# One block of programs for all stages behind the setup, with semaphore waits in place of the barriers between them

## Chip, cores and metric

One core of one Trainium2 chip. The metric is device time in microseconds, the median of the runs of a kernel; lower is better.

## The reference, cut to what matters

```python
x = x + attn_a(layernorm(x))   # norm, cumprod(cos) per head, FFN 16 -> 512 -> 128, norm
x = x + ffn(layernorm(x))      # top-1 of 8 experts, 128 -> 512 -> 128, gelu
x = x + attn_b(layernorm(x))   # 16 heads of 8, causal, relu(q k) * R_hat, softmax
x = x + ffn(layernorm(x))      # the same experts again

R_hat = (1 + exp(v)) / (1 + exp(v - w * R))        # R = |i - j|, one table per head
scores = where(causal, -inf, relu(q @ k.T) * R_hat[None])
```

x has 16 sequences of 256 tokens of 128 channels, 4,096 tokens in all, in float32.

## The kernel before

The kernel runs eight stages one after the other, each in a `Block` of its own that ends with a barrier of all engines (the projection and the attention share one): setup, attention A with the first logits, first route, first experts, projection and attention B, its output with the second logits, second route, second experts. Tokens lie in 32 tiles of 128 rows. A route sorts the tokens by expert: GpSimd scatters 32 tiles to `slots` in DRAM by indirect DMA. The experts then load 39 slot tiles, multiply on TensorE, and GpSimd stores each result to its token's row, again by indirect DMA; the projection reads these rows back. The first route also builds `table`, R_hat for all heads: exponentials on ScalarE, reciprocal and product on VectorE, a mask by `affine_select` on GpSimd.

Of the kernel before, what the change touches and what calls it, by code (L numbers as in the profile page):

```python
# [13 lines left out]
P = 128  # L14
# [47 lines left out]
def block_a(nc, x, y, t1, t2, xb, w, const, x_here, loads, load_later, routed):  # L62
# [5 lines left out]
    with ExitStack() as stack:  # L68
# [52 lines left out]
        block = stack.enter_context(nc.Block())  # L121
# [271 lines left out]
    return used  # L393


def range_of(first, last):

    return range(first.num, last[-1] + 1)


def number_tokens(nc, routed):

    nc.gpsimd.iota(routed[:, :, 2 * C:ROW], pattern=[[P, NT], [0, 1]], base=0, channel_multiplier=1,
                   allow_small_or_imprecise_dtypes=True)


def route(nc, tag, routed, const, slots_dram, slots_empty, table=None, big_here=None, passed=None):
# [4 lines left out]
    with ExitStack() as stack:  # L412
# [23 lines left out]
        scattered = stack.enter_context(nc.semaphore(tag + "scattered"))  # L436
        dve_step = stack.enter_context(nc.semaphore(tag + "dve_step"))
        if table is not None:
            dist = stack.enter_context(nc.sbuf_tensor("pt_dist", [P, SEQ], FP32))
            minus_w, ev, top = (stack.enter_context(nc.sbuf_tensor("pt_" + n, [P, NH], FP32))  # L440
                                for n in ("minus_w", "ev", "top"))
            grown = stack.enter_context(nc.sbuf_tensor("pt_grown", [P, NH, SEQ], FP32))
            dist_made, dist_ready, grown_made, grown_step, weights, masked = (
                stack.enter_context(nc.semaphore("pt_" + n))
                for n in ("dist_made", "dist_ready", "grown_made", "grown_step", "weights", "masked"))
        block = stack.enter_context(nc.Block())

        @block.vector
        def _(dve):
# [8 lines left out]

# [54 lines left out]
            if table is not None:  # L513
                dve.wait_ge(grown_made, 1 + NH)
                nc.vector.tensor_scalar(top[:, :], ev[:, :], 1.0, float(1.0 / np.sqrt(HD)), ALU.add, ALU.mult)
                nc.vector.tensor_scalar(grown[:, :, :], grown[:, :, :], 1.0, None, ALU.add).then_inc(grown_step, 1)
                dve.wait_ge(grown_step, 1)
                nc.vector.reciprocal(grown[:, :, :], grown[:, :, :]).then_inc(grown_step, 1)
                dve.wait_ge(grown_step, 2)
                nc.vector.tensor_tensor(table[:, :, :], grown[:, :, :],  # L520
                                        top[:, :].unsqueeze(2).broadcast_to((P, NH, SEQ)), ALU.mult).then_inc(weights, 1)

        if table is not None:
            @block.scalar
            def _(act):
                nc.scalar.activation(ev[:, :], const["v"][:, :], ACT.Exp).then_inc(grown_made, 1)
                act.wait_ge(dist_ready, 1)
                for h in range(NH):
                    nc.scalar.activation(grown[:, h, :], dist[:, :], ACT.Exp, bias=const["v"][:, h:h + 1],
                                         scale=minus_w[:, h:h + 1]).then_inc(grown_made, 1)  # L530

            @block.sync
            def _(sp):
                sp.wait_ge(big_here, BIG_LOADS)

        @block.gpsimd
        def _(pool):
            if table is not None:
                nc.gpsimd.iota(dist[:, :], pattern=[[-1, SEQ]], base=P, channel_multiplier=1,
                               allow_small_or_imprecise_dtypes=True).then_inc(dist_made, 1)  # L540
            pool.wait_ge(slots_empty, SLOTS_EMPTY)
            pool.wait_ge(slots_ready, 1)
            for t in range(NT):
                nc.gpsimd.indirect_dma_start(  # L544
                    out=slots_dram[:, :], out_offset=bass.IndirectOffsetOnAxis(ap=const["slot"][:, t:t + 1], axis=0),
                    in_=routed[:, t, :], in_offset=None).then_inc(scattered, 16)
            if table is not None:
                pool.wait_ge(weights, 1)
                nc.gpsimd.affine_select(out=table[:, :, :], in_=table[:, :, :], compare_op=ALU.is_ge, fill=-1.0,
                                        base=P, pattern=[[0, NH], [-1, SEQ]], channel_multiplier=1).then_inc(masked, 1)  # L550
                pool.wait_ge(masked, 1)

                nc.gpsimd.sem_clear(passed)
            pool.wait_ge(scattered, 16 * NT)
# [9 lines left out]
def expert_tiles(nc, tag, w, const, slots_dram, y_dram):  # L564
# [5 lines left out]
    with ExitStack() as stack:  # L570
        xt = stack.enter_context(nc.sbuf_tensor(tag + "xt", [P, U, ROW], FP32))
        up_w = [stack.enter_context(nc.sbuf_tensor(tag + f"up_w{u}", [P, HID], FP32)) for u in range(2)]
        gate = stack.enter_context(nc.sbuf_tensor(tag + "gate", [P, U], FP32))
        number = stack.enter_context(nc.sbuf_tensor(tag + "number", [P, U], U32))
        yt = stack.enter_context(nc.sbuf_tensor(tag + "yt", [P, U, C], FP32))
        xT = stack.enter_context(nc.sbuf_tensor(tag + "xT", [P, 2, P], FP32))
        hidT = stack.enter_context(nc.sbuf_tensor(tag + "hidT", [P, 2, HID], FP32))
# [4 lines left out]
        stored = [stack.enter_context(nc.semaphore(tag + f"stored{u}")) for u in range(U)]  # L582
# [9 lines left out]
        block = stack.enter_context(nc.Block())  # L592
# [32 lines left out]
        @block.sync  # L625
        def _(sp):
            def load_next(i, u):


                sp.wait_ge(y_sbuf, i * U + (u + 1))  # L630
                sp.dma_start(xt[:, u, :], slots_dram[bass.ds(i * (U * P) + (U + u) * P, P), :]).then_inc(loaded[u], 16)

            for u in range(U):
                sp.dma_start(xt[:, u, :], slots_dram[u * P:(u + 1) * P, :]).then_inc(loaded[u], 16)
            with nc.sync.Fori(0, TURNS - 1) as i:
                for u in range(U):
                    load_next(i, u)
            for u in range(SLOT_TILES - TURNS * U):
                load_next(TURNS - 1, u)
# [12 lines left out]
        def _(pool):  # L652
# [15 lines left out]
            for u in range(U):  # L668
                pool.wait_ge(stored[u], 16 * len(range(u, SLOT_TILES, U)))

        @block.vector
        def _(dve):
# [23 lines left out]

            in_steps(nc.vector, ((copy_up_w, 0), (copy_x, 0), (copy_number, 1), (add_x, 2)))

        @block.tensor
        def _(pe):  # L700
# [43 lines left out]
            in_steps(nc.tensor, ((turn_x, 0), (up, 1), (down, 2)), load_experts)  # L744

# [71 lines left out]
def project(nc, block, x, y, const, table, y_rows, outputs_here, v_ones, q_dram, k_dram, places):  # L817
# [4 lines left out]
    with ExitStack() as stack:  # L822
# [27 lines left out]
        def _(pool):  # L850
            nc.gpsimd.memset(v_ones[:, :, HD:HD + 1], 1.0).then_inc(ones_set, 1)
            nc.gpsimd.affine_select(out=places["near_table"][:, :, :], in_=table[:, :, SEQ - P:SEQ],
# [75 lines left out]
        def _(sp):  # L928
            load_outputs(sp, y, y_rows, outputs_here)
# [46 lines left out]
def attend(nc, block, const, v_ones, table, q_dram, k_dram, places, ctx_out):  # L976
# [14 lines left out]
    with ExitStack() as stack:  # L991
# [6 lines left out]
        def sem(name):  # L998
# [16 lines left out]
        bank_blank, ctxT_sbuf, turned_back, rec_done, ctx_done = (sem(n) for n in (  # L1015
            "bank_blank", "ctxT_sbuf", "turned_back", "rec_done", "ctx_done"))
# [220 lines left out]
def attention_out(nc, x, ctx, routed, w, const, logits_bank):  # L1237


    with ExitStack() as stack:  # L1240
# [16 lines left out]
        block = stack.enter_context(nc.Block())  # L1257
# [24 lines left out]
        def _(pool):  # L1282
# [10 lines left out]
            number_tokens(nc, routed)  # L1293
            staged(((add_bo, 0), (power, 1)))

# [17 lines left out]
        def _(pe):  # L1313
            def turn_ctx(c):
                if c >= 2:
                    pe.wait_ge(ctxT_sbuf, c - 1)
# [31 lines left out]
            staged(((turn_ctx, 0), (turn_xn, 4), (out, 1), (logits, 4)))  # L1348

# [7 lines left out]
def program(nc, ins, out):  # L1357
# [6 lines left out]
    with ExitStack() as stack:  # L1364
# [26 lines left out]
        big_here = stack.enter_context(nc.semaphore("big_here"))  # L1391
        view = "p (t c) -> p t c"
        x3 = x[:, :].rearrange(view, c=C)
        with ExitStack() as inner:
# [3 lines left out]
            made = setup(nc, ins, x, blank, w, const, rows, x_here, loads)  # L1398

# [14 lines left out]
            with ExitStack() as scratch:  # L1414
                y, t1, xb = (scratch.enter_context(nc.sbuf_tensor(n, [P, NT * C], FP32)) for n in ("y", "t1", "xb"))
                passed = block_a(nc, x, y, t1, t2, xb, w, const, x_here, loads, load_later, routed)
            route(nc, "r1_", routed, const, slots[0], slots_empty, table, big_here, range_of(made, passed))
        expert_tiles(nc, "e1_", w, const, slots[0], y_dram)
        with ExitStack() as inner:
            def inner_sb(name, shape, dt=FP32):  # L1420
# [12 lines left out]
                          near_made=inner.enter_context(nc.semaphore("near_made")),  # L1433
                          near_table=inner_sb("near_table", [P, NH, P]))
            block = inner.enter_context(nc.Block())
# [3 lines left out]
        with ExitStack() as inner:  # L1439
            const["logits_bank"] = inner.enter_context(nc.psum_tensor("logits_bank2", [P, NT * NE], FP32))  # L1440
            routed = inner.enter_context(nc.sbuf_tensor("routed2", [P, NT, ROW], FP32))
            attention_out(nc, x, t2, routed, w, const, const["logits_bank"])
            route(nc, "r2_", routed, const, slots[1], slots_empty)
        expert_tiles(nc, "e2_", w, const, slots[1], out)
# [87 lines left out]
```

## Time and profile before

| what | us |
|---|---|
| median of 3 runs (lowest, highest) | 792.83 (790.38, 794.24) |
| profiled execution, its own time | 792.59 |
| its span | 790.9 |
| TensorE / VectorE / ScalarE / GpSimd busy | 546.6 / 477.4 / 375.5 / 490.2 |
| first scatter to last, first route | 187.37 to 232.56 |
| first experts' loads to their last store's issue | 239.70 to 326.27 |
| attention B, up to its last division's end | 610.98 |
| second experts' loads to their last store's issue | 700.71 to 785.94 |
| expert stores' landing, median from issue | 2.3 |

An engine is busy while it runs an instruction of work; waits are not counted. In the timeline a row has the start, the duration and the engine; "SPq" rows are DMA transfers being issued by SyncE. A DMA's landing is counted from the start of its issue.

### The profile page before, as it was taken

What the parts mean: (1) busy time and instruction counts of PE and PEld (TensorE: products, weight loads), DVE (VectorE), ACT (ScalarE), POOL (GpSimd) and SP (SyncE); (2) the same over time, 40 slices, a digit from 0 to 9 for tenths busy, and PEclk for the clock granted to TensorE, in tenths of its full rate; (3) what the DMA queues carried; (4) which work ended last, traced back from release to release, by engine and by line L of the source; (5) the groups of instructions that cost most, each with busy time, mean ns of one, the idle gap of its engine ahead of it and who ended that gap; (6) DMA issues with size and microseconds to landing.
All of it is one profiled execution on the core that took longest, in us unless ns stands there. A gap on an engine that the chain in (4) does not pass through costs nothing. (4 is left out here: it accounts for less than half of the span.)

```text
span 790.9 us, 17116 instructions
## 1 busy us (share of the span) xinstructions
PE 546.6 (69%) x5170; PEld 458.3 (58%) x5171; DVE 477.4 (60%) x1725; ACT 375.5 (47%) x677; POOL 490.2 (62%) x497
## 2 busy tenths in 40 slices
PE   0097998830007999367699999999998740049996
PEld 0054655630006999344588888888886730049996
DVE  0468888429923444278688888878784962014442
ACT  1466887434002222146578888887886310012331
POOL 3557787324782655546778788787875716726554
PEclk9995777665557999879699999999999965569998
DMA  9992000001212333238622332323220002223331
GB/s 238 283 296 71 0 2 1 0 0 40 103 70 78 97 96 90 58 98 243 200 94 76 107 94 98 103 82 120 75 67 1 1 1 80 107 77 99 94 95 32
DMA packets 58277, 70.51 MB, mean 89 GB/s; under 512 B 6485, under 2 KB 50778, under 8 KB 55936
## 3 DMA queue, kind: packets, MB, share of 16 engines
q1 hardware_dynamic: 48448, 55.33, 24.3%
q0 software_dynamic: 5568, 12.63, 4.6%
q10 hardware_dynamic: 4224, 2.10, 1.0%
q8 instruction: 17, 0.28, 0.1%
q14 instruction: 20, 0.16, 0.1%
HBM read 38.50 MB, written 30.09 MB: 87 GB/s over the span
## 5 line engine op out<-in xcount | busy, mean ns | idle before, releaser
L1202 POOL TENSOR_TENSOR t_weighted<-t_weighted,t_top 128x1024 f32<-128x1024 f32 x96 | 180.5, 1894 | 41.0 <-DVE t_top L1161 25.2
L1222 ACT ACTIVATE t_probs<-t_turned 128x512 f32<-128x512 f32 x192 | 104.3, 598 | 11.4 <-PE t_turned L1096 11.3
L1096 PE MATMUL t_turned<-ident,t_weighted 128*128 128x128 f32 x768 | 104.1, 280 | 2.4 <-ACT t_probs L1222 2.3
L721 PE MATMUL e_xT_bank<-ident,e_xt 128*128 128x128 f32 x78 | 22.8, 294 | 117.8 <-DMA e_xt<-slots 114.9
L647 ACT ACTIVATE e_hidT<-e_hid_bank 128x512 f32<-128x512 f32 x78 | 46.6, 597 | 114.9 <-PE e_hid_bank L729 114.9
L688 DVE COPY e_up_w<-w 128x512 f32 x78 | 33.4, 428 | 111.4 <-PEq L412 44.0
L544 POOL DMA_INDIRECT slots<-routed,slot x64 | 66.5, 1040 | 46.6 <-DVE slot L498 27.7
L1169 DVE CUSTOM_DVE_ANT_0 t_weighted<-t_score,table 128x256 f32<-128x256 f32 x256 | 92.8, 421 | 2.0 <-PE t_turned L1096 2.0
L1096 PEld LDWEIGHTS t_turned<-ident,t_weighted 128*128 128x128 f32 x768 | 87.3, 143 | 6.0 <-issue 3.9
L729 PE MATMUL e_hid_bank<-e_xT,e_up_w 128*128 128x128 f32 x624 | 87.3, 285 | 0.2
L739 PE MATMUL e_y_bank<-w,e_hidT 128*128 x624 | 82.8, 276 | 0.2
L721 PEld LDWEIGHTS e_xT_bank<-ident,e_xt 128*128 128x128 f32 x78 | 11.5, 147 | 121.1 <-DMA e_xt<-slots 116.4
L729 PEld LDWEIGHTS e_hid_bank<-e_xT,e_up_w 128*128 128x128 f32 x624 | 78.7, 198 | 2.4 <-issue 0.8
L1213 ACT ACTIVATE t_score<-t_score 128x1024 f32<-128x1024 f32 x64 | 64.6, 1009 | 25.1 <-PE t_score L1084 24.4
L739 PEld LDWEIGHTS e_y_bank<-w,e_hidT 128*128 128x128 f32 x624 | 75.9, 192 | 0.6 <-issue 0.6
L647 ACT ACT_TABLE_LOAD x2 | 2.6, 1283 | 108.8 <-PEq L412 108.8
L367 PEld LDWEIGHTS a_ffn_bank<-w2T,a_hT 128*128 128x128 f32 x256 | 45.7, 278 | 12.7 <-issue 9.8
L659 POOL DMA_INDIRECT out<-e_yt,e_number x39 | 39.4, 1010 | 20.6 <-issue 20.6
L659 POOL DMA_INDIRECT expert_out<-e_yt,e_number x39 | 39.8, 1020 | 19.8 <-issue 19.8
L1116 PE MATMUL t_ctxT_bank<-t_probs,values 128*9 128x128 f32 x1536 | 51.5, 275 | 0.2 <-ACT t_probs L1222 0.2
L358 PE MATMUL a_h_bank<-a_qT,w1T 16*128 16x512 f32 x64 | 47.6, 892 | 4.0 <-ACT a_hT L317 2.0
L367 PE MATMUL a_ffn_bank<-w2T,a_hT 128*128 128x128 f32 x256 | 48.6, 370 | 1.2 <-ACT a_hT L317 1.2
(197 smaller groups left out, 1131.2 us busy)
## 6 DMA issues: line engine op xcount, KB each, us to landing
slots<-blank SPq DMA_DIRECT2D x2, 5011.5 KB, 32.7
e_xt<-slots SPq DMA_DIRECT2D x78, 128.5 KB, 2.1
qs<-query_parts SPq DMA_DIRECT2D x48, 192.0 KB
ks<-key_parts SPq DMA_DIRECT2D x48, 192.0 KB
query_parts<-p_split_q SPq DMA_DIRECT2D x16, 192.0 KB, 2.8
key_parts<-p_split_k SPq DMA_DIRECT2D x16, 192.0 KB, 3.6
values<-v_ones SPq DMA_DIRECT2D x16, 144.0 KB, 2.1
x<-in_L_attn_a_x ACTq DMA_DIRECT2D x8, 256.0 KB, 8.4
```

Of the source, the lines that this page charges most:

```text
L367: last = nc.tensor.matmul(ffn_bank[c % 2][:, k * C:(k + 1) * C], hT[:, f, k * P:(k + 1) * P], const["w2T"][:, f, :], start=(f == 0 and k = ...
L544: nc.gpsimd.indirect_dma_start(out=slots_dram[:, :], out_offset=bass.IndirectOffsetOnAxis(ap=const["slot"][:, t:t + 1], axis=0), in_=route ...
L647: nc.scalar.activation(hidT[:, u % 2, :], hid_bank[u % 2][:, :], ACT.Gelu_apprx_tanh).then_inc(hid_sbuf, 1)
L659: nc.gpsimd.indirect_dma_start(out=y_dram[:, :], out_offset=bass.IndirectOffsetOnAxis(ap=number[:, u:u + 1], axis=0), in_=yt[:, u, :], in_ ...
L729: last = nc.tensor.matmul(hid_bank[u % 2][:, k * P:(k + 1) * P], up_w[u % 2][:, k * P:(k + 1) * P], xT[:, u % 2, :], start=True, stop=True)
L739: last = nc.tensor.matmul(y_bank[u % 2][:, 0:C], hidT[:, u % 2, k * P:(k + 1) * P], w["w2"][:, bass.ds(e * (NHC * C) + k * C, C)], start=( ...
L1096: last = nc.tensor.transpose(turned_bank[half][:, j * P:(j + 1) * P], weighted[u % W][:, (half * 4 + j) * P:(half * 4 + j + 1) * P], const ...
L1116: last = nc.tensor.matmul(ctxT_bank[k * GAP:k * GAP + HD + 1, h // PER * P:(h // PER + 1) * P], values[b][:, (j * NH + h) * (HD + 1):(j * ...
L1169: last = nc.vector.tensor_tensor_reduce(out=weighted[u % W][:, own], in0=score_banks[u % 2][:, own], in1=table[:, head + k, SEQ - keys:SEQ ...
L1202: nc.gpsimd.tensor_tensor(view, view, tops[u % W][:, 0:heads].unsqueeze(2).broadcast_to((P, heads, (tile + 1) * P)), ALU.subtract).then_in ...
L1213: nc.scalar.activation(score_banks[u % 2][:, :], score_banks[u % 2][:, :], ACT.Relu).then_inc(relu_done, 1)
L1222: nc.scalar.activation(probs[u % 4][:, half * 512:(half + 1) * 512], turned_bank[half][:, :], ACT.Exp).then_inc(exped, 1)
```

## The change

All stages but the setup go into one block. `project` waits for the stores, `expert_tiles` for the scatter, `route` for the logits, `attention_out` for each chunk of the context. The mask select moves from the first route to the projection, the product from VectorE to ScalarE, the numbering of tokens behind GpSimd's other work, the expert buffers to SBUF's other end.

```diff
 def route(...):
+            dve.wait_ge(logits_psum, NCH)
             step(nc.vector.tensor_tensor(logits[:, :, :], const["logits_bank"]...
...
-                dve.wait_ge(grown_step, 2)
-                nc.vector.tensor_tensor(table[:, :, :], grown[:, :, :],
-                                        top[:, :].unsqueeze(2).broadcast_to((P, NH, SEQ)), ALU.mult).then_inc(weights, 1)
...
-            @block.sync
-            def _(sp):
-                sp.wait_ge(big_here, BIG_LOADS)
+                act.wait_ge(grown_step, 2)
+                for h in range(NH):
+                    last = nc.scalar.activation(table[:, h, :], grown[:, h, :], ACT.Identity, scale=top[:, h:h + 1])
+                last.then_inc(weights, 1)
...
             pool.wait_ge(slots_empty, SLOTS_EMPTY)
+            if numbered is not None:
+                pool.wait_ge(numbered, 1)
             pool.wait_ge(slots_ready, 1)
...
-            if table is not None:
-                pool.wait_ge(weights, 1)
-                nc.gpsimd.affine_select(out=table[:, :, :], in_=table[:, :, :], compare_op=ALU.is_ge, fill=-1.0,
-                                        base=P, pattern=[[0, NH], [-1, SEQ]], channel_multiplier=1).then_inc(masked, 1)
-                pool.wait_ge(masked, 1)
-
+            if passed is not None:
                 nc.gpsimd.sem_clear(passed)
-            pool.wait_ge(scattered, 16 * NT)
 def expert_tiles(...):
-        xt = stack.enter_context(nc.sbuf_tensor(tag + "xt", [P, U, ROW], FP32))
+        xt = stack.enter_context(nc.sbuf_tensor(tag + "xt", [P, U, ROW], FP32, side="right"))
...
-        block = stack.enter_context(nc.Block())
...
+            sp.wait_ge(scattered, 16 * NT)
             for u in range(U):
                 sp.dma_start(xt[:, u, :], slots_dram[u * P:(u + 1) * P, :]).then_inc(loaded[u], 16)
...
-            for u in range(U):
-                pool.wait_ge(stored[u], 16 * len(range(u, SLOT_TILES, U)))
...
+            if big_here is not None:
+                dve.wait_ge(big_here, BIG_LOADS)
+def all_stored(eng, stored):
+    for u in range(WORD):
+        eng.wait_ge(stored[u], 16 * len(range(u, SLOT_TILES, WORD)))
 def project(...):
             nc.gpsimd.memset(v_ones[:, :, HD:HD + 1], 1.0).then_inc(ones_set, 1)
+            pool.wait_ge(places["weights"], 1)
+            nc.gpsimd.affine_select(out=table[:, :, :], in_=table[:, :, :], compare_op=ALU.is_ge, fill=-1.0, base=P,
+                                    pattern=[[0, NH], [-1, SEQ]], channel_multiplier=1).then_inc(places["masked"], 1)
+            pool.wait_ge(places["masked"], 1)
...
+            all_stored(sp, places["stored"])
             load_outputs(sp, y, y_rows, outputs_here)
 def attention_out(...):
-            number_tokens(nc, routed)
             staged(((add_bo, 0), (power, 1)))
+            number_tokens(nc, routed).then_inc(numbered, 1)
...
             def turn_ctx(c):
+                pe.wait_ge(ctx_done, 4 * (c + 1))
```

## Rows read from the trace of the kernel before

**Rows 1.** Timeline of the first route's end: start, duration, engine, line, what.

```profile
231.60 0.96 POOL L544 DMA_INDIRECT slots<-routed,slot  x1 [0.30 <-issue]
232.57 3.72 POOL L549 TENSOR_SCALAR_AFFINE_SELECT table<-table 128x4096 f32<-128x4096 f32 x1
239.70 3.02 SPq L634 DMA_DIRECT2D e_xt<-slots  x6
```

**Rows 2.** Timeline of the first experts' end and of the second route's.

```profile
325.27 1.00 POOL L659 DMA_INDIRECT expert_out<-e_yt,e_number  x1 [0.16 <-issue]
331.19 5.34 SPq L751 DMA_DIRECT2D x<-expert_out  x8
...
695.17 0.96 POOL L544 DMA_INDIRECT slots<-routed,slot  x1 [0.30 <-issue]
700.71 2.73 SPq L634 DMA_DIRECT2D e_xt<-slots  x6
```

**Rows 3.** DMA issues, first route's and second's scatters: median from issue to landing.

```profile
slots<-routed,slot POOLq DMA_INDIRECT x64, 2.6
```

More of the change, by code:

```diff
@@ L59, in end, with block_a @@
         assert self.n == self.per_run
-def block_a(nc, x, y, t1, t2, xb, w, const, x_here, loads, load_later, routed):
+def block_a(nc, block, x, y, t1, t2, xb, w, const, x_here, loads, load_later, routed):
     N = CT * C
@@ L391, in _ @@
             in_steps(((turn_q, 2), (turn_xn, 4), (ffn, 2), (logits_alone, 4)))
-    return used
+    return used, logits_psum
 def range_of(first, last):
@@ L401, in number_tokens, with route @@
 def number_tokens(nc, routed):
-    nc.gpsimd.iota(routed[:, :, 2 * C:ROW], pattern=[[P, NT], [0, 1]], base=0, channel_multiplier=1,
-                   allow_small_or_imprecise_dtypes=True)
-def route(nc, tag, routed, const, slots_dram, slots_empty, table=None, big_here=None, passed=None):
+    return nc.gpsimd.iota(routed[:, :, 2 * C:ROW], pattern=[[P, NT], [0, 1]], base=0, channel_multiplier=1,
+                          allow_small_or_imprecise_dtypes=True)
+def route(nc, block, tag, routed, const, slots_dram, slots_empty, logits_psum, scattered, table=None, weights=None,
+          passed=None, numbered=None):
     with ExitStack() as stack:
@@ L435, in route @@
         slots_ready = stack.enter_context(nc.semaphore(tag + "slots_ready"))
-        scattered = stack.enter_context(nc.semaphore(tag + "scattered"))
         dve_step = stack.enter_context(nc.semaphore(tag + "dve_step"))
@@ L442, in route @@
             grown = stack.enter_context(nc.sbuf_tensor("pt_grown", [P, NH, SEQ], FP32))
-            dist_made, dist_ready, grown_made, grown_step, weights, masked = (
+            dist_made, dist_ready, grown_made, grown_step = (
                 stack.enter_context(nc.semaphore("pt_" + n))
-                for n in ("dist_made", "dist_ready", "grown_made", "grown_step", "weights", "masked"))
-        block = stack.enter_context(nc.Block())
+                for n in ("dist_made", "dist_ready", "grown_made", "grown_step"))
         @block.vector
@@ L561, in _, with expert_tiles @@
             nc.tensor.matmul(pR[:, 1, :], const["ones"][:, :], oh, start=True, stop=True).then_inc(counts_psum, 1)
-def expert_tiles(nc, tag, w, const, slots_dram, y_dram):
+def expert_tiles(nc, block, tag, w, const, slots_dram, y_dram, scattered, stored, big_here=None):
     U = WORD
     with ExitStack() as stack:
-        xt = stack.enter_context(nc.sbuf_tensor(tag + "xt", [P, U, ROW], FP32))
[L572 to L577, printed above, removed]
+        xt = stack.enter_context(nc.sbuf_tensor(tag + "xt", [P, U, ROW], FP32, side="right"))
+        up_w = [stack.enter_context(nc.sbuf_tensor(tag + f"up_w{u}", [P, HID], FP32, side="right")) for u in range(2)]
+        gate = stack.enter_context(nc.sbuf_tensor(tag + "gate", [P, U], FP32, side="right"))
+        number = stack.enter_context(nc.sbuf_tensor(tag + "number", [P, U], U32, side="right"))
+        yt = stack.enter_context(nc.sbuf_tensor(tag + "yt", [P, U, C], FP32, side="right"))
+        xT = stack.enter_context(nc.sbuf_tensor(tag + "xT", [P, 2, P], FP32, side="right"))
+        hidT = stack.enter_context(nc.sbuf_tensor(tag + "hidT", [P, 2, HID], FP32, side="right"))
         xT_bank = [stack.enter_context(nc.psum_tensor(tag + f"xT_bank{b}", [P, 512], FP32)) for b in range(2)]
@@ L581, in expert_tiles @@
         loaded = [stack.enter_context(nc.semaphore(tag + f"loaded{u}")) for u in range(U)]
-        stored = [stack.enter_context(nc.semaphore(tag + f"stored{u}")) for u in range(U)]
         xT_psum = stack.enter_context(nc.semaphore(tag + "xT_psum"))
@@ L591, in expert_tiles @@
         y_sbuf = stack.enter_context(nc.semaphore(tag + "y_sbuf"))
-        block = stack.enter_context(nc.Block())
         TURNS = SLOT_TILES // U
@@ L1014, in attend @@
             "scored", "relu_done", "weighted_done", "topped", "shifted", "turned", "exped", "averaged"))
-        bank_blank, ctxT_sbuf, turned_back, rec_done, ctx_done = (sem(n) for n in (
-            "bank_blank", "ctxT_sbuf", "turned_back", "rec_done", "ctx_done"))
+        bank_blank, ctxT_sbuf, turned_back, rec_done = (sem(n) for n in (
+            "bank_blank", "ctxT_sbuf", "turned_back", "rec_done"))
+        ctx_done = places["ctx_done"]
         def in_steps(eng, stages):
@@ L1234, in _, with attention_out @@
             in_steps(nc.scalar, ((relu, 0), (exp, 4), (keep_ctxT, 5)))
-def attention_out(nc, x, ctx, routed, w, const, logits_bank):
+def attention_out(nc, block, x, ctx, ctx_done, routed, w, const, logits_bank):
     with ExitStack() as stack:
@@ L1256, in attention_out @@
         xn_ready, xnT_psum, xnT_sbuf, logits_psum = sem("xn_ready"), sem("xnT_psum"), sem("xnT_sbuf"), sem("logits")
-        block = stack.enter_context(nc.Block())
+        numbered = sem("numbered")
         @block.vector
@@ L1348, in _ @@
             staged(((turn_ctx, 0), (turn_xn, 4), (out, 1), (logits, 4)))
+    return logits_psum, numbered
 INPUTS = ["L0_attn_a_x", "L0_attn_a_w1", "L0_attn_a_b1", "L0_attn_a_w2", "L0_attn_a_b2", "L0_attn_a_gamma1",
@@ L1391, in program @@
         big_here = stack.enter_context(nc.semaphore("big_here"))
+        scattered = [stack.enter_context(nc.semaphore(f"scattered{n}")) for n in range(2)]
+        stored = [[stack.enter_context(nc.semaphore(f"stored{n}_{u}")) for u in range(WORD)] for n in range(2)]
+        weights = stack.enter_context(nc.semaphore("weights"))
         view = "p (t c) -> p t c"
@@ L1398, in program @@
             made = setup(nc, ins, x, blank, w, const, rows, x_here, loads)
+            block = stack.enter_context(nc.Block())
             def load_later(sp):
@@ L1415, in program @@
                 y, t1, xb = (scratch.enter_context(nc.sbuf_tensor(n, [P, NT * C], FP32)) for n in ("y", "t1", "xb"))
-                passed = block_a(nc, x, y, t1, t2, xb, w, const, x_here, loads, load_later, routed)
-            route(nc, "r1_", routed, const, slots[0], slots_empty, table, big_here, range_of(made, passed))
-        expert_tiles(nc, "e1_", w, const, slots[0], y_dram)
+                passed, logits_psum = block_a(nc, block, x, y, t1, t2, xb, w, const, x_here, loads, load_later, routed)
+            route(nc, block, "r1_", routed, const, slots[0], slots_empty, logits_psum, scattered[0], table, weights,
+                  range_of(made, passed))
+        expert_tiles(nc, block, "e1_", w, const, slots[0], y_dram, scattered[0], stored[0], big_here)
         with ExitStack() as inner:
@@ L1433, in program @@
                           near_made=inner.enter_context(nc.semaphore("near_made")),
+                          masked=inner.enter_context(nc.semaphore("masked")),
+                          ctx_done=inner.enter_context(nc.semaphore("ctx_done")),
+                          weights=weights, stored=stored[0],
                           near_table=inner_sb("near_table", [P, NH, P]))
-            block = inner.enter_context(nc.Block())
             project(nc, block, x, x3, const, table, y_rows, outputs_here, v_ones[:, :].rearrange("p (g d) -> p g d", d=HD + 1),
@@ L1441, in program, with _ @@
             routed = inner.enter_context(nc.sbuf_tensor("routed2", [P, NT, ROW], FP32))
-            attention_out(nc, x, t2, routed, w, const, const["logits_bank"])
-            route(nc, "r2_", routed, const, slots[1], slots_empty)
-        expert_tiles(nc, "e2_", w, const, slots[1], out)
+            logits_psum, numbered = attention_out(nc, block, x, t2, places["ctx_done"], routed, w, const, const["logits_bank"])
+            route(nc, block, "r2_", routed, const, slots[1], slots_empty, logits_psum, scattered[1], numbered=numbered)
+        expert_tiles(nc, block, "e2_", w, const, slots[1], out, scattered[1], stored[1])
+        @block.gpsimd
+        def _(pool):
+            all_stored(pool, stored[1])
 def setup(nc, ins, x, blank, w, const, rows, x_here, loads):
```

## Prediction

> TensorE bounds the attention loop and the two expert stages, which keep their instructions; the change acts on the seams between stages, where every engine waits for a store or a scatter through GpSimd's queue and then for the end of the block.
>
> First route: the last scatter is issued at 231.60 us, the mask select holds GpSimd to 236.29, and the expert loads are issued only at 239.70 [rows 1]. A scatter lands a median 2.6 us after its issue [rows 3], so the data lie ready near 234.2. With the select moved and the loads waiting for the scatter alone, they start near 234.4: minus 5.3.
>
> First experts to projection: the last store is issued at 325.27, landed near 327.6 by its median of 2.3 us, and the loads start at 331.19 [rows 2]. GpSimd meanwhile does the fill (1.0), the select (3.7) and the near table (2.0) from 326.3 to 333.0, so its first power, at 336.09 before, comes near 333.1: minus 3.0. Second route: issue 695.17, landing near 697.8, loads at 700.71 [rows 2, 3]: minus 2.9.
>
> The other seams, without a DMA, cost little: 176.44 to 176.76 and 645.10 to 645.42, together minus 0.5; attention's last division ends at 610.98, and the first turns no longer wait for it and the 0.33 us behind: minus 0.9. The product moved to ScalarE (16 activations of about 0.6 us after the reciprocal's end at 217.1) ends near 227, under the scatter: 0.
>
> Sum minus 12.6 us: 780.3 us, 776 to 787.
>
> Against it: if the waits after a landing are the DMA's own and not the block's, the seams keep them; the select then runs behind the fill from 331.2, pushes the first power to 338, and with loops, 395 us together, 2% longer from another code layout, the kernel takes 798 us.
>
> Chances: faster by over 0.5% 0.92, within 0.5% 0.06, slower 0.02.

## The result and the profile after

The changed kernel takes 781.11 us (median of 4 runs, 779.05 to 783.42) against 793.54 us before (4 runs): a ratio of 0.9846, 95% interval 0.9812 to 0.9879. The profiled executions have spans of 779.6 and 790.9 us.

The timeline of the kernel after at the first route's end (start, duration, engine, line, what) answers to [rows 1]:

```profile
228.65 0.96 POOL L541 DMA_INDIRECT slots<-routed,slot  x1 [0.30 <-issue]
231.32 2.71 SPq L624 DMA_DIRECT2D e_xt<-slots  x6
```

The loads follow the last scatter's issue by 2.67 us, where they took 8.10. The same view behind the first experts, answering to [rows 2]:

```profile
315.38 1.00 POOL L649 DMA_INDIRECT expert_out<-e_yt,e_number  x1 [0.16 <-issue]
316.37 1.04 POOL L847 MEMSET v_ones<- 128x512 f32 x1
317.23 3.76 POOL L849 TENSOR_SCALAR_AFFINE_SELECT table<-table 128x4096 f32<-128x4096 f32 x1
317.64 5.38 SPq L747 DMA_DIRECT2D x<-expert_out  x8
...
321.13 2.00 POOL L852 TENSOR_SCALAR_AFFINE_SELECT near_table<-table 128x2048 f32<-128x2048 f32 x1
...
322.09 1.07 DVE L779 TENSOR_SCALAR p_vare<-p_mv 128x4 f32<-128x4 f32 x1
...
323.24 1.04 POOL L858 TENSOR_TENSOR p_rstd<-p_vare,minus_half 128x4 f32<-128x4 f32 x1
```

The loads come 2.26 us after the last store's issue (5.92 before). GpSimd uses the time of their landing for the mask and the near table. Last, the second route's end and the end of the kernel, with the span in the view's first line:

```profile
681.41 0.96 POOL L541 DMA_INDIRECT slots<-routed,slot  x1 [0.30 <-issue]
684.12 2.73 SPq L624 DMA_DIRECT2D e_xt<-slots  x6
...
core 0 of [0], span 779.6 us
...
767.87 1.00 POOL L649 DMA_INDIRECT out<-e_yt,e_number  x1 [0.16 <-issue]
```

The seam is down from 5.54 to 2.71 us. But the end, from the last store's issue to the span's end, is up to 11.73 us from the 5.96 us of the kernel before:

```profile
core 0 of [0], span 790.9 us
...
784.94 1.00 POOL L659 DMA_INDIRECT out<-e_yt,e_number  x1 [0.16 <-issue]
```

The whole difference of the two spans, by stretches between rows that both traces have:

| stretch | before | after | difference |
|---|---|---|---|
| start to first scatter | 187.37 | 187.35 | -0.02 |
| first route: first scatter's issue to the last's | 44.23 | 41.30 | -2.93 |
| last scatter's issue to first experts' loads | 8.10 | 2.67 | -5.43 |
| first experts, loads to last store's issue | 85.57 | 84.06 | -1.51 |
| last store's issue to projection's first power | 10.82 | 7.86 | -2.96 |
| first power to attention's last division's end | 274.89 | 274.17 | -0.72 |
| from there to the second route's first instruction | 34.44 | 34.25 | -0.19 |
| second route, to the last scatter's issue | 49.75 | 49.75 | 0.00 |
| last scatter's issue to second experts' loads | 5.54 | 2.71 | -2.83 |
| second experts, loads to last store's issue | 84.23 | 83.75 | -0.48 |
| last store's issue to the end | 5.96 | 11.73 | +5.77 |
| sum | 790.9 | 779.6 | -11.3 |

Two entries ask for a cause: the 5.77 us more at the end, and the 2.93 us less in the first route's scatters. And what at a seam is it that took 3 us behind a landing, when the two seams without a DMA took 0.3?

### The profile page after: what moved, and what is told of

Its sections match the earlier page's. It is cut to its first block and busy times, and to the rows that moved or that the text cites. A ratio compares the mean times of both kernels' runs of the same rounds, so it can differ in the third digit from the quotient of the medians.

```text
span 779.6 us, 17067 instructions
## 1 busy us (share of the span) xinstructions
PE 550.6 (71%) x5170; PEld 461.2 (59%) x5171; DVE 474.3 (61%) x1724; ACT 381.4 (49%) x693; POOL 486.8 (62%) x497
## 5 line engine op out<-in xcount | busy, mean ns | idle before, releaser
L541 POOL DMA_INDIRECT slots<-routed,slot x64 | 63.6, 994 | 51.5 <-DVE slot L496 32.6
L665 DVE COPY e_xT<-e_xT_bank 128x128 f32<-128x128 f32 x78 | 22.1, 284 | 58.0 <-PE e_xT_bank L711 58.0
L357 PE MATMUL a_h_bank<-a_qT,w1T 16*128 16x512 f32 x64 | 49.7, 933 | 2.3 <-ACT a_qT L308 1.3
```

The lines of the kernel that those rows point to most:

```text
L357: nc.tensor.matmul(h_bank[f % 2][:, :], const["w1T"][:, f * P:(f + 1) * P], qT[:, :], start=True, stop=True).then_inc(h_psum, 1)
L541: nc.gpsimd.indirect_dma_start(out=slots_dram[:, :], out_offset=bass.IndirectOffsetOnAxis(ap=const["slot"][:, t:t + 1], axis=0), in_=route ...
```

## Experiments

Four theories. A: the wait behind a landing was the drain of GpSimd (the instruction `nc.gpsimd.drain()`) that each block's end holds; it grows with the indirect DMAs since the drain before, and the one block's only drain now pays for all 142 of them. B: the longer end belongs to the one block itself. C: the seams' wait was the barrier of five engines and the jump into new code. D: the product on VectorE held up GpSimd's scatters. The first four kernels ran on one chip against the kernel before at 791.27 us, the last two on one at 790.79, so 2.3 and 2.8 us faster than in the result above. The executions differ ahead of everything that these edits touch: the first scatter's issue lies anywhere from 181.41 to 187.37 us after the start. So the stretches carry the verdicts, and the medians go beside them.

### Two drains where GpSimd is idle

```diff
             if passed is not None:
                 nc.gpsimd.sem_clear(passed)
+            nc.gpsimd.drain()
```

> The changed kernel with two more drains of GpSimd, one behind each route's scatters, where the trace shows GpSimd idle for 9.4 and 10.0 us before the first store. Theory A: what the seams lost and the end now pays is the drain of GpSimd at a block's end, and it grows with the indirect DMAs since the drain before; from the last store's issue to the end it is 5.96 us with 39 of them in the kernel before and 11.76 us with 142 in the changed one. With 39 left for the last drain the end falls back to about 6.0 us and the kernel takes about 775.3 us, no seam longer. Theory B: the end is longer because of the one block itself (its code, its semaphores, its barrier): the end stays at 11.8 us and the time at 781 us.

Measured: 774.34 us, ratio 0.9783 (0.9738 to 0.9828). Timeline of its end:

```profile
core 0 of [0], span 772.2 us
...
766.22 1.00 POOL L650 DMA_INDIRECT out<-e_yt,e_number  x1 [0.16 <-issue]
```

The end is back at 5.98 us, and the seams have 2.66, 2.25 and 2.60 us, as without the drains. The block is still one, so B falls: the 5.77 us are GpSimd's drain, and it costs nothing where GpSimd waits anyway.

### One drain ahead of the second scatters

```diff
                 pool.wait_ge(numbered, 1)
+                nc.gpsimd.drain()
             pool.wait_ge(slots_ready, 1)
```

> The changed kernel with one more drain of GpSimd, ahead of the second route's scatters, where GpSimd waits 16.8 us for the slots. 71 indirect DMAs are left for the last drain. Theory A, a drain that grows with their number: by the line through 39 (5.96 us) and 142 (11.76 us) the end takes about 7.8 us, the kernel about 777.1 us. A drain that costs the same whenever it is the first or the last of a long block, whatever the number: 6.0 us, 775.3 us. Theory B, the one block: 11.8 us, 781 us.

Measured: 776.08 us, ratio 0.9821 (0.9771 to 0.9872).

```profile
core 0 of [0], span 771.1 us
...
762.50 1.00 POOL L650 DMA_INDIRECT out<-e_yt,e_number  x1 [0.16 <-issue]
```

The end takes 8.60 us with 71 indirect DMAs left: between 5.98 (39) and 11.73 (142), so the drain does grow with their number, but 0.8 us above the straight line. From 39 to 71 each adds 0.08 us, from 71 to 142 each 0.04.

### Drains put back into the seams, and the same without them

Both let GpSimd release the loads by a relay: it waits for the landing and raises a semaphore for which SyncE's loads wait, still with no barrier of the other engines. The second is the first without the two lines marked here.

```diff
+            pool.wait_ge(scattered, 16 * NT)
+            nc.gpsimd.drain()                        # first kernel only
+            pool.sem_inc(const["relay"], 1)
...
-            sp.wait_ge(scattered, 16 * NT)
+            sp.wait_ge(const["relay"], 1 if big_here is not None else 3)
...
+            all_stored(pool, places["stored"])
+            nc.gpsimd.drain()                        # first kernel only
+            pool.sem_inc(const["relay"], 1)
             nc.gpsimd.memset(v_ones[:, :, HD:HD + 1], 1.0).then_inc(ones_set, 1)
...
-            all_stored(sp, places["stored"])
+            sp.wait_ge(const["relay"], 2)
```

> The changed kernel, in which the loads behind each scatter and behind the first experts' stores wait for GpSimd: it waits for the landing, drains and then raises a semaphore. One block still, no barrier of the other engines. Theory A: each seam takes its wait back, 2.7 to 3.6 us behind the landing (first and second route each about 3.1 us longer, the first experts' seam about 5 us with the fill and the masks behind the drain), and the end gives back 5.8 us: about 786 us. Theory C, that the seams lost the barrier of five engines and the jumps into the next block's code: no drain is felt, the seams stay within 0.5 us, except for the fill and masks starting 2.3 us later: about 783.5 us with the end at 11.8 us.

> As the kernel with drains at the three seams, without the drains: GpSimd waits for the landing and raises the semaphore at once. Theory A: the relay costs 0.1 to 0.3 us at each route's seam, the first experts' seam up to 2.5 us because the fill and the masks now start behind the landing, and the end stays at 11.8 us: about 783.8 us. If the relay and not the drain were the cost at a seam, the two routes' seams would be 3 us longer here too and the time about 789 us.

Measured: with drains 784.10 us, ratio 0.9896 (0.9848 to 0.9945); without 781.59 us, ratio 0.9884 (0.9839 to 0.9929). The medians alone hardly part them, since what the drains cost at the seams comes off the end (5.98 against 11.79 us). The timelines do. With drains, around the first experts:

```profile
226.94 0.96 POOL L541 DMA_INDIRECT slots<-routed,slot  x1 [0.30 <-issue]
232.16 2.70 SPq L627 DMA_DIRECT2D e_xt<-slots  x6
...
316.55 1.00 POOL L652 DMA_INDIRECT expert_out<-e_yt,e_number  x1 [0.16 <-issue]
322.09 2.03 SPq L750 DMA_DIRECT2D x<-expert_out  x4
```

Without:

```profile
224.96 0.96 POOL L541 DMA_INDIRECT slots<-routed,slot  x1 [0.30 <-issue]
227.59 2.70 SPq L626 DMA_DIRECT2D e_xt<-slots  x6
...
311.97 1.00 POOL L651 DMA_INDIRECT expert_out<-e_yt,e_number  x1 [0.16 <-issue]
314.23 2.03 SPq L749 DMA_DIRECT2D x<-expert_out  x4
```

Issue to loads, with and without: 5.22 and 2.63 us behind the first scatters, 5.54 and 2.26 behind the stores, 5.43 and 2.54 behind the second scatters. A drain of GpSimd by itself costs 2.59 us behind 32 scatters, 3.28 behind 39 stores and 2.89 behind the next 32 scatters. It does not go by the time since the last drain: the 39 stores came within some 90 us of one, the second 32 scatters some 365 us after one. The relay without drains costs the loads nothing that shows, but the projection's first power comes 9.04 us after the last store's issue instead of 7.86, as the fill and the masks now start behind the landing. In the kernel before, the two seams without the mask took 5.92 and 5.54 us, so the drain accounts for nearly all of their wait behind the landing, and C has at most 0.4 us left there. At the first seam the loads came 3.41 us after the mask's end (236.29 to 239.70), so 0.8 us beyond the drain of 2.59 stay open.

### The product back on VectorE

```diff
                 nc.vector.reciprocal(grown[:, :, :], grown[:, :, :]).then_inc(grown_step, 1)
+                dve.wait_ge(grown_step, 2)
+                nc.vector.tensor_tensor(table[:, :, :], grown[:, :, :],
+                                        top[:, :].unsqueeze(2).broadcast_to((P, NH, SEQ)), ALU.mult).then_inc(weights, 1)
...
-                act.wait_ge(grown_step, 2)
-                for h in range(NH):
-                    last = nc.scalar.activation(table[:, h, :], grown[:, h, :], ACT.Identity, scale=top[:, h:h + 1])
-                last.then_inc(weights, 1)
```

> The changed kernel with the table's product back on VectorE, one instruction of 128 x 4096 ahead of the first experts' copies; ScalarE has none of it. In the trace of the kernel before one scatter, issued at 218.33 us while that product ran (217.18 to 221.60), took 4.11 us to issue and all others at its side 0.96; in the changed kernel none there takes over 1.17 and the last scatter is issued 2.95 us earlier. Theory D, the product on VectorE holds up GpSimd's issue: one scatter of about 4.1 us comes back, the first scatter to the last takes 44.2 us again in place of 41.3, and the time is about 784 us. Theory E, that the scatters gained from something else in the change (no barrier, order of code): they take 41.3 us as in the changed kernel and the time stays at 781 us.

Measured: 781.75 us, ratio 0.9874 (0.9839 to 0.9909), which does not part it from the changed kernel by time. Its timeline does. VectorE's product beside GpSimd's scatters, in the kernel before and then in this one:

```profile
217.18 4.42 DVE L520 TENSOR_TENSOR table<-pt_grown,pt_top 128x4096 f32<-128x4096 f32 x1
218.33 4.11 POOL L544 DMA_INDIRECT slots<-routed,slot  x1 [0.30 <-issue]
```

```profile
214.09 0.96 POOL L540 DMA_INDIRECT slots<-routed,slot  x1 [0.30 <-issue]
214.20 4.42 DVE L518 TENSOR_TENSOR table<-pt_grown,pt_top 128x4096 f32<-128x4096 f32 x1
215.35 4.10 POOL L540 DMA_INDIRECT slots<-routed,slot  x1 [0.30 <-issue]
...
219.76 0.96 POOL L540 DMA_INDIRECT slots<-routed,slot  x1 [0.30 <-issue]
```

One scatter's issue, begun while the product runs, takes 4.10 us again and ends 0.83 us after the product, and the first to the last takes 44.22 us, as before the change (44.23). So the product on VectorE does hold up GpSimd's scatters (D), and its place is not indifferent. That its 2.9 us reach the end is read from the stretches, since no median here is that fine.

### The mask back behind the first scatters

```diff
+            if table is not None:
+                pool.wait_ge(weights, 1)
+                nc.gpsimd.affine_select(out=table[:, :, :], in_=table[:, :, :], compare_op=ALU.is_ge, fill=-1.0, base=P,
+                                        pattern=[[0, NH], [-1, SEQ]], channel_multiplier=1).then_inc(const["masked"], 1)
+                pool.wait_ge(const["masked"], 1)
             if passed is not None:
                 nc.gpsimd.sem_clear(passed)
...
-            pool.wait_ge(places["weights"], 1)
-            nc.gpsimd.affine_select(out=table[:, :, :], ...).then_inc(places["masked"], 1)
-            pool.wait_ge(places["masked"], 1)
+            pool.wait_ge(const["masked"], 1)
```

> The changed kernel with the table's mask back behind the first route's scatters on GpSimd; the loads still wait for the scatter alone. Theory F, the waits made the gain at this seam and the mask's place made none: from the last scatter's issue to the loads 2.7 us as in the changed kernel, the mask (3.7 us) over before the first store, and the projection's first power about 0.9 us earlier against the loads of its rows than in the changed kernel, as GpSimd is free sooner: about 780.2 us. Theory G, that the mask's new place carries the gain: the loads start 3.7 us later and the time is about 785 us.

Measured: 778.54 us, ratio 0.9840 (0.9799 to 0.9881).

```profile
225.21 0.96 POOL L541 DMA_INDIRECT slots<-routed,slot  x1 [0.30 <-issue]
226.18 3.73 POOL L546 TENSOR_SCALAR_AFFINE_SELECT table<-table 128x4096 f32<-128x4096 f32 x1
227.77 2.71 SPq L629 DMA_DIRECT2D e_xt<-slots  x6
...
311.96 1.00 POOL L654 DMA_INDIRECT expert_out<-e_yt,e_number  x1 [0.16 <-issue]
...
318.62 0.17 DVE L784 TENSOR_SCALAR p_vare<-p_mv 128x4 f32<-128x4 f32 x1
...
318.87 1.04 POOL L860 TENSOR_TENSOR p_rstd<-p_vare,minus_half 128x4 f32<-128x4 f32 x1 [3.01 <-DVE p_vare L784]
```

The loads start 2.56 us behind the last scatter's issue while the mask still runs: once they wait for the scatter alone, the mask's place is worth nothing at this seam. The first power comes 6.91 us after the last store's issue, 0.95 earlier than in the changed kernel, and GpSimd idles 3.01 us before it. So it was the new wait that shortened the seam behind the scatters, not the mask's move.

## Why the total was right, and which terms were not

The forecast was 780.3 us, 12.6 less than before (792.83 less 12.6 is 780.2, a slip of rounding). Measured were 781.11 against 793.54 us, and 11.3 us between the profiled executions.

Right, and for most of the gain: the three seams, or stretches between two stages, behind indirect DMAs. The forecast read that data had landed some 3 us or more before anyone loaded them and put the loads at the landing; behind the first experts it let the projection's first power wait for GpSimd's fill and masks, and there it came, 0.11 us after the near table's end at 323.13 us. Forecast were 5.3, 3.0 and 2.9 us less; measured 5.43, 2.96 (to the first power) and 2.83. This is the main cause of the measured outcome, 11.2 us together. The forecast called the wait "the end of the block"; the runs name it. It is the drain of GpSimd inside the block's end: with only a drain of GpSimd put back ahead of the three loads, and no barrier, the loads come 5.2 to 5.5 us behind the last issue; with the loads released by GpSimd in the same way and no drain, 2.3 to 2.6. At the first seam, behind the scatters, the drain is 2.6 of the 5.43 us; for 2.0 us of the rest the block's end had waited for the mask, which ran until 236.29 us, and 0.8 stay open. The Trainium skill, "VectorE: DVE Perf Modes", section "The DRAIN you can't avoid", has boilerplate DRAINs of a kernel's start and end at a constant of about 12 ns on all five engines. GpSimd's drain here is another one: behind 32 to 39 indirect DMAs it took 2.6 to 3.3 us, and no run here shows the boilerplate ones.

Half right: at the first of these seams the forecast took the moved mask and the wait for the scatter as one step. With the mask put back behind the scatters and the wait kept, the loads still came 2.56 us behind the last scatter, so the new wait did it; the move made the projection's first power 0.95 us later.

Wrong by omission: the end of the kernel, which the sum left as it was. It went from 5.96 to 11.73 us, 5.8 us of the gain given back. The drains at the seams were not done away with but put off to the one that is left, behind all 142 indirect DMAs instead of 39. With two drains placed where GpSimd idles behind the scatters, the end took 5.98 us again and the kernel 774.34 us, on a chip on which the kernel before took 791.27.

Wrong in size: the product's move from VectorE to ScalarE, set at 0 because it would end under the scatters. It does, at 223.63 us, but on VectorE it held up the scatters: one issue took 4.11 us instead of 0.96 while the product ran. The move gave 2.9 us, and with the product back on VectorE the scatters took 44.22 us again instead of 41.30. The Trainium skill, "GPSIMD Engine Reference", section "Specifications", says that GpSimd's way to SBUF is shared with VectorE, with contention when a VectorE instruction has two SBUF inputs; the product has two, and the trace agrees: the issue of 4.10 us began while the 4.42 us product ran and ended 0.83 us after it.

Wrong in effect: 0.9 us for TensorE's first turns (transposes) of the context, which no longer wait for the end of attention's last division. They did start sooner, 0.78 us ahead of that end instead of 0.33 behind it, but from there to the second route's first instruction only 0.19 us were saved. The barrier that fell away ahead of that route gave more than this by itself: from the last logits to the route 0.32 us before and 0.03 after. The other barrier without a DMA, behind the first logits, went from 0.32 to 0.04 us, so the 0.5 us that the forecast gave the two was about right (0.57). The windows of the 34 us of the output stage (columns: window, length, busy us and count of PE, PEld, DVE, ACT, POOL, PE clock, DMA share, GB/s), before and then after:

```profile
611.00:645.00 34.00, 25.71 (x192) 23.41 (x192) 24.75 (x112) 9.28 (x16) 18.64 (x17) 0.91 0.01 1
```

```profile
597.40:631.40 34.00, 27.40 (x187) 25.74 (x185) 24.85 (x113) 10.22 (x17) 16.11 (x15) 0.82 0.00 1
```

The granted clock was 0.91 before and 0.82 after, and TensorE was busy 1.7 us longer, though five matmul records fewer lie in the window. Cut into stretches of 4 us from the last division's end, the clock was 1.00 up to 28 us before the change. After it, TensorE was busy 3.76 and 1.34 us in the first two stretches, both at 1.00, and all of the next two, at 0.51, about the lower of its two levels (1.2 and 2.4 GHz), and at 0.64, a mix of both. There the lead goes: the first four additions of the output to x come 1.1 us earlier against the division's end than before, the last four 0.1 us later. The six other kernels built from the changed one show 0.50 to 0.53 and 0.61 to 0.68 in these stretches, with at most 0.1 us of the lead left behind them. Why the clock fell sooner there was not tried.

So the total came out by luck, because the misses cancel: 2.9 us for the product, and 1.5 and 0.5 us in the two expert stages and 0.7 in the attention that no run here explains, against 5.8 us at the end, 1.0 us that TensorE's first turns did not give (the output stage, from the division's end to the last logits, took 34.22 us instead of 34.12) and 0.3 us by which this execution came later to its first route. Of the first experts' 1.5 us, 1.14 lie ahead of their first store's issue (9.60 us after the loads' issue before, 8.46 after): TensorE's first matmul comes 2.08 us behind that issue instead of 2.95, and what made it so is open. The runs of one kernel, moreover, spread over 4.4 and 7.7 us, so a forecast within 0.8 us of the median says little by itself. The way to a slower kernel, that the waits are the DMA's own and another code layout makes the loops 2% longer, did not come about: the loads follow the median landing (2.6 us for scatters, 2.3 for stores) within 0.15 us, and the attention and both expert stages took no longer than before.

## What to carry to other kernels

A barrier after indirect DMAs of GpSimd is dear for its drain, not for the five engines that meet: let the reader wait for the DMA's semaphore and keep the drain off the path. A drain that is put off is paid at the end, so place one where GpSimd idles; here that was worth another 5.8 us of end. And look at what VectorE runs beside a train of scatters: an instruction off the path can still hold up the one that is on it.

## What the runs showed of the hardware

- The end of the kernel, from the last store's issue, took 5.96 to 5.98 us with 39 indirect DMAs since GpSimd's last drain, 8.60 with 71 and 11.73 to 11.79 with 142: it grows with their number, by 0.08 us each and then by 0.04; why it flattens was not tried.
- A barrier of all engines with no DMA before it took 0.3 us (176.44 to 176.76 and 645.10 to 645.42 us in the kernel before).
- VectorE's instructions hold up a scatter's issue unequally. Beside the product of 4.42 us, which has two inputs, one issue took 4.11 us instead of 0.96. Beside a TENSOR_SCALAR of 2.29 us and one input (189.07 to 191.36 us in the kernel before, 128 x 4096) the second scatter's issue took 2.56 us and ended 0.11 us after it, in every kernel here; nothing moved that one, and the second route's second scatter, with no such instruction beside it, took 0.96 us. Beside a RECIPROCAL of 25.75 us none of 20 issues took longer.
- GpSimd seems to hold up VectorE too: while the near table was made (321.13 to 323.13 us), VectorE's 128 x 4 instruction took 1.07 us instead of 0.17 and ended at 323.16, as the near table did. With the mask back behind the scatters GpSimd was idle by then, and the same instruction took 0.17 us. The power, at 323.24, lost 0.1 us by it at most, as GpSimd makes it too.
